# A graph attention layer on one core: the masks' counting row and the weight columns in PSUM

## The chip, the cores and the metric

The kernel runs on one core of a Trainium2 chip. The metric is the device time of one execution in microseconds (us). The engines are named as the profile names them: PE is TensorE (PEld its weight loads), DVE is VectorE, ACT is ScalarE, POOL is GpSimd, SP is SyncE, which only issues transfers here. SBUF and PSUM are the two on-chip memories; PE writes its results to PSUM, and POOL and the DMA engines work on SBUF.

## The reference

There are 50,000 nodes with 128 features, and 50,000 edges sorted by destination, each with 64 features. The layer is a graph attention with four heads of 32:

```
h = relu(layernorm(x))
node = h @ W_node.T             # 4 heads x 32
e    = edge_attr @ W_edge.T
att  = leaky(sum([node[src], node[dst], e] * a))          # per edge and head
m    = max(segment_max(att, dst), 0);  ex = exp(att - m[dst])
denom = segment_sum(ex, dst) + (edges - degree) * exp(-m)
out  = x + segment_sum((ex / denom[dst]) * node[src], dst)
```

## The kernel before

The nodes are cut into 500 units of 100 nodes (NT); a unit's edges fit into a window of 128 edges (P), one edge to a partition. Four units (GU) make a group, five groups (GB) a batch, so there are 125 steps in 25 batches. Each engine runs its own stream, a software pipeline written out by hand: at step t every engine calls, in a fixed order, the stages of the groups that are due, some of them many steps behind (v and the sums are worked out 15 and 16 steps behind the statistics). Semaphores alone hold the engines together.

What each engine does for a group:

- POOL gathers the source nodes' rows: four indirect DMAs (L747), one for each unit, which take their row numbers from the SBUF table idx. A gather's buffer xs is one of five, so it may start when ACT is done with the group five before it. Three groups are gathered ahead.
- SP loads the nodes, the edges and rel_row, and stores the output.
- DVE reads xs and xn for the layer norm (L862, L866), builds maskT for the destinations (L894), and negmean (L876). Once in a batch come the attention's steps on small tiles (L917 to L1055). For the group 15 steps back it builds mask (L884) and v (L902).
- ACT applies the layer norm's mean and the relu (L1122, L1126) and copies PE's results out of PSUM.
- PE turns the rows, multiplies them with the weights, and sums the weighted messages by destination (L1210, L1213) with mask as one factor and v as the other.

Once in a batch PE turns the finished weights (wrow) into columns (L1292, fifth step of a batch), and spreads the destinations' terms with 20 small matmuls (L1300, z3_done) in the same step. In the step after, DVE scales the columns into wcol (L1060). The lines that the change touches or that matter for it:

```
gp.indirect_dma_start(out=xs[...], in_=x, in_offset=bass.IndirectOffsetOnAxis(ap=idx[:, b, u:u + 1], axis=0))   # L747
nc.vector.tensor_tensor(mask[:, s.at % SHORT, :, :], node_iota[:, :].unsqueeze(1).broadcast_to([P, GU, NT]),    # L884
                        rel_col[:, bass.ds(s.value(GU), GU)].unsqueeze(2).broadcast_to([P, GU, NT]), ALU.is_equal)
nc.vector.tensor_tensor(v[...],                                                                               # L902
                        hs[:, b, us, 0:D].rearrange("p u (h j) -> p u h j", h=H),
                        wcol[:, b, us, :].unsqueeze(3).broadcast_to([P, GU, H, HD]), ALU.mult)
dve.wait_ge(w_T, s.turns(GB, 1, 1))                                                                           # L1059
nc.vector.tensor_tensor(wcol[:, b, :, :], pw_c, rstd[:, b, :, 0]..., ALU.mult).then_inc(w_col, 1)             # L1060
```

node_iota is the row 0 to 99 on every partition, rel_col each edge's destination within its unit, hs the projected source rows with their attention terms. mask and v are the two longest of DVE's frequent operations, and all of mask, v and their four inputs lie in SBUF. pw_c, the turned weights, lies in the PSUM bank p_z.

Of the kernel before, what the change touches and what calls it, by code (L numbers as in the profile page):

```python
# [370 lines left out]
def gat_layer(nc, x, src, dst, edge, w_node, w_edge, att, out):  # L371
# [10 lines left out]
    H = att.shape[0]  # L382
# [3 lines left out]
    P = 128  # L386
    NT = 100
    UNITS = N // NT
    GU = 4
    STEPS = UNITS // GU  # L390
    GB = 5
    BU = GU * GB
    BATCHES = STEPS // GB
    UH = BU * H
    LONG = 4 * GB
    BR = LONG // GB
    SHORT = 4
# [20 lines left out]
    with ctx:  # L418
        def sb(name, shape, dt=f32):
            return ctx.enter_context(nc.sbuf_tensor(name, shape, dt))  # L420

        def pb(name, shape, dt=f32):
            return ctx.enter_context(nc.psum_tensor(name, shape, dt))

        def sem(name):
            return ctx.enter_context(nc.semaphore(name))


        ident = sb("ident", [P, P])
        node_iota = sb("node_iota", [P, NT])  # L430
# [28 lines left out]
        mask = sb("mask", [P, SHORT, GU, NT])  # L459
        rel_row = sb("rel_row", [NT, GB, GU, P], bf16)  # L460
        maskT = sb("maskT", [NT, BR, BU, P], bf16)
        moments = sb("moments", [P, BR, BU, 2, 2, 3])
        wcol = sb("wcol", [P, BR, BU, H])
        rstd = sb("rstd", [P, BR, BU, 2])
        flags = sb("flags", [UH, BR, P + 1])

# [63 lines left out]
        wrow = sb("wrow", [UH, P])  # L530
# [4 lines left out]
        p_z = pb("p_z", [P, 512])  # L535
        p_h = pb("p_h", [P, 2, 512])
        p_out = pb("p_out", [P, GU, D])
        p_att = pb("p_att", [P, 2, 512])
# [5 lines left out]
        p_z3 = p_att[:, :, 2 * UH:5 * UH].rearrange("p b (u k h) -> p b u k h", u=BU, k=3)  # L544

        pz_T = p_att[0:UH, :, 0:P]
        pw_c = p_z[:, 0:UH].rearrange("p (u h) -> p u h", u=BU)


        dst_loaded, w_loaded = sem("dst_loaded"), sem("w_loaded")  # L550
# [6 lines left out]
        relbf_ready, rel_stored = sem("relbf_ready"), sem("rel_stored")  # L557
        rel_loaded = [sem(f"rel_loaded{i}") for i in range(GB)]
        rel_ready, srcf_ready, rel_turned, src_turned = sem("rel_ready"), sem("srcf_ready"), sem("rel_turned"), sem("src_turned")
        cols_ready = sem("cols_ready")  # L560
        att_blocks, w_products, w_ready = sem("att_blocks"), sem("w_products"), sem("w_ready")

        src_gathered = [sem(f"src_gathered{i}") for i in range(GB)]
# [15 lines left out]
        tgt_steps, tgt3_ready, z3_done = sem("tgt_steps"), sem("tgt3_ready"), sem("z3_done")  # L579
# [3 lines left out]
        sum_steps, wrow_ready, w_T, w_col = sem("sum_steps"), sem("wrow_ready"), sem("w_T"), sem("w_col")  # L583
# [20 lines left out]
        def within(s):  # L604

            return s.turn is not None or 0 <= s.at < STEPS

        def wait(engine, semaphore, value):

            if not isinstance(value, int) or value > 0:  # L610
                engine.wait_ge(semaphore, value)
# [150 lines left out]
        def _(dve):  # L762
# [43 lines left out]
            dve.wait_ge(src_turned, 1)  # L806
            nc.vector.tensor_copy(src_col[:, :], p_z[:, 0:UNITS]).then_inc(cols_ready, 1)
            dve.wait_ge(cols_ready, 1)
            for b in range(2):
                nc.vector.tensor_copy(idx[:, b, :], src_col[:, b * BU:(b + 1) * BU]).then_inc(idx_ready, 1)  # L810

# [7 lines left out]
            dve.wait_ge(rel_turned, 1)  # L819
            nc.vector.tensor_copy(rel_col[:, :], p_src[:, :, :].rearrange("p u e -> p (u e)")[:, 0:UNITS]).then_inc(cols_ready, 1)  # L820
            dve.wait_ge(cols_ready, 2)

            def edges_held(n):

                flat = dst_rel[:, :, :].rearrange("p c e -> p (c e)")  # L830
                if n == 0:
                    nc.vector.tensor_scalar(inside[:, :], flat, 0.0, 0.0, ALU.is_ge, ALU.add, accum_out=from_first[:, :]).then_inc(held_steps, 1)
                elif n == 1:
                    nc.vector.tensor_tensor(order[:, :, :], dst_rel[:, :, 1:P], dst_rel[:, :, 0:P - 1], ALU.is_lt).then_inc(held_steps, 1)
                elif n == 2:
                    dve.wait_ge(held_steps, 2)
                    nc.vector.tensor_scalar(inside[:, :], flat, float(NT), 0.0, ALU.is_ge, ALU.add, accum_out=past_last[:, :]).then_inc(held_steps, 1)
                elif n == 3:
                    nc.vector.tensor_reduce(inversions[:, :], order[:, :, :].rearrange("p c e -> p (c e)"), axis=AX.X, op=ALU.add).then_inc(held_steps, 1)
                elif n == 4:  # L840
                    dve.wait_ge(held_steps, 4)
                    nc.vector.tensor_tensor(held[:, :], from_first[:, :], past_last[:, :], ALU.subtract).then_inc(held_steps, 1)
                elif n == 5:
                    dve.wait_ge(held_steps, 5)
                    nc.vector.tensor_tensor(held[:, :], held[:, :], inversions[:, :], ALU.subtract).then_inc(held_ready, 1)
# [33 lines left out]
            def masks(s):  # L879

                wait(dve, sums_done, s.value(1, 1 - SHORT))
                nc.vector.tensor_tensor(mask[:, s.at % SHORT, :, :], node_iota[:, :].unsqueeze(1).broadcast_to([P, GU, NT]),  # L884
                                        rel_col[:, bass.ds(s.value(GU), GU)].unsqueeze(2).broadcast_to([P, GU, NT]),
                                        ALU.is_equal)

# [19 lines left out]
            def batch_of(s):  # L907
                return (s.at // GB) % BR, s.turns(GB)
# [148 lines left out]
            def weight_columns(s):  # L1057
                b, _ = batch_of(s)
                dve.wait_ge(w_T, s.turns(GB, 1, 1))  # L1059
                nc.vector.tensor_tensor(wcol[:, b, :, :], pw_c, rstd[:, b, :, 0].unsqueeze(2).broadcast_to([P, BU, H]),  # L1060
                                        ALU.mult).then_inc(w_col, 1)

            def step(t, at):
# [38 lines left out]
                if within(t + -WEIGHED):  # L1102
                    masks(t + -WEIGHED)
                for n in range(2 * GU + 1, 2 * GU + 6):
                    small_part(n)
                if weighing and g == 0:
                    weight_columns(t + -3 * GB)
# [62 lines left out]
        def _(pe):  # L1170
# [69 lines left out]
            def products(s):  # L1240

                b, us = place(s)
                pe.wait_ge(edge_T_sb, s.value(1, 1))

                wait(pe, diff_ready, s.turns(GB, 1, -1))
                for q in range(2):
                    u = us.start + 2 * q
                    last = nc.tensor.matmul(p_edge[:, b % 2, u:u + 2, :], efT[:, s.at % SHORT, q, :], w_edge2[:, :, :],  # L1248
                                            start=True, stop=True)
                last.then_inc(edge_done, 1)  # L1250
                pe.wait_ge(node_T_sb, s.value(1, 1))
                for i, u in enumerate(range(us.start, us.stop)):
                    last = nc.tensor.matmul(p_tgt[:, b % 2, u, :], rnT[:, s.at % SHORT, i, :], w_tgt[:, :], start=True, stop=True)  # L1253
                last.then_inc(tgt_done, 1)
# [14 lines left out]
            def step(t, at):  # L1269
                g = at % GB  # L1270
                closing = at >= GB and within(t + -GB + -g)
                ended = at >= 2 * GB and within(t + -2 * GB + -g)
                b = (at // GB - 1) % 2
                if t.turn is None and at == MULTIPLIED:

                    pe.wait_ge(held_ready, 1)
                    nc.tensor.matmul(p_z[0:1, 0:1], held[:, :], ones[0:UP, 0:1], start=True, stop=True).then_inc(held_summed, 1)

                    pe.wait_ge(rel_stored, 16)
                    pe.wait_ge(same_stored, 16 * H)  # L1280
                if ended and g == 1:

                    pe.wait_ge(z_ready, t.turns(GB, 1, -1))
                    nc.tensor.transpose(pz_T[:, 1 - b, :], z_l[:, :, :].rearrange("p u h -> p (u h)"), ident[:, :]).then_inc(z_T, 1)
                if ended and g == 4:

                    pe.wait_ge(wrow_ready, t.turns(GB, 1, -1))

                    if t.turn is None:
                        pe.wait_ge(holds_ready, 1)  # L1290
                    wait(pe, w_col, t.turns(GB, 1, -2))
                    nc.tensor.transpose(pw_c.rearrange("p u h -> p (u h)"), wrow[:, :], ident[0:UH, 0:UH]).then_inc(w_T, 1)  # L1292
                if within(t + -MULTIPLIED):
                    products(t + -MULTIPLIED)
                if closing and g == 4:

                    pe.wait_ge(tgt3_ready, t.turns(GB))
                    pe.wait_ge(maskT_ready, t.turns(GB, GB))
                    for u in range(BU):
                        last = nc.tensor.matmul(p_z3[:, b, u, :, :], maskT[:, (at // GB - 1) % BR, u, :], tgt3[:, u, :, :], start=True, stop=True)  # L1300
                    last.then_inc(z3_done, 1)
                if within(t + -SUMMED):
                    sums(t + -SUMMED)
                bank_of_h(t)
                if within(t + -TURNED):
                    transposes(t + -TURNED)

            pipeline(pe, step)

        windows.close()  # L1310
# [24 lines left out]
```

## Time and profile before

| what | value |
|---|---|
| three timed runs | 764.0, 771.59 and 768.02 us, median 768.02 |
| profiled execution | span 764.4 us from the first to the last instruction; no other time is listed for it, and its span lies at the lowest of the three runs |
| busy share of the span | PE 88%, DVE 78%, PEld 78%, ACT 76%, POOL 70% |
| granted clock of PE, mean | 0.949 |
| gathers (L747) | 500, the first starts at 36.6 us, the last at 706.8 us |

A batch takes about 27 us in the middle of the run. All engines are busy between 70 and 90%, so the shares alone do not say which of them sets the pace. Times in the rows are microseconds unless marked ns, and L-numbers are lines of the kernel before.

### The profile page before, as it was taken

The page shows a single profiled execution, that of the slowest core. Times are in us where ns is not written, and L with a number is a line of the kernel's source. Part 1 is how long each engine was busy: PE and PEld are TensorE (multiplying, and loading weights), DVE is VectorE, ACT ScalarE, POOL GpSimd, SP SyncE. Part 2 cuts the span into 40 slices and gives each one's busy share as a digit, 9 for nine tenths or more (in the row PEclk, how much of TensorE's full clock was granted, in tenths as well). Part 3 has the DMA queues.
Part 4 walks back from the last instruction along what each step waited for, and adds up shares of the span by engine and source line. Part 5 has one row for each costly group of instructions (what it writes and reads, how often), then busy time and mean ns, then how long its engine had stood idle before and what let it go on. Part 6 is the DMA issues. An engine that isn't in the chain of part 4 may idle for free.

```text
span 764.4 us, 22138 instructions
## 1 busy us (share of the span) xinstructions
PE 670.2 (88%) x5575; PEld 593.1 (78%) x5575; DVE 599.6 (78%) x2577; ACT 580.2 (76%) x1676; POOL 534.7 (70%) x521
## 2 busy tenths in 40 slices
PE   1117898999899989989989999989999999989987
PEld 1017888888788878878878988879888798878864
DVE  3234569897988987987988998789798888978893
ACT  0036988789789878878878998879898798879632
POOL 3577777777777777777777777777777777777000
PEclk9999988999999998989989999989999999999998
DMA  1446776567677667776667777767876757676133
GB/s 31 72 123 145 170 168 148 149 169 182 155 168 175 167 153 176 182 172 156 167 157 172 179 177 186 182 157 172 186 174 177 179 151 189 167 171 163 47 92 77
DMA packets 211713, 118.14 MB, mean 155 GB/s; under 512 B 86619, under 2 KB 203388, under 8 KB 211568
## 3 DMA queue, kind: packets, MB, share of 16 engines
q1 hardware_dynamic: 194672, 82.96, 43.9%
q0 software_dynamic: 16896, 33.58, 20.0%
q8 instruction: 51, 0.84, 0.5%
q14 instruction: 94, 0.77, 0.3%
HBM read 89.68 MB, written 26.76 MB: 152 GB/s over the span
## 4 chain that ended last, share of the span: by engine, by line
PE 36%; DMA 14%; issue 13%; POOL 12%; DVE 11%; ACT 9%; SPq 4%; POOLq 0%; ACTq 0%; DVEq 0%
POOL xs L747 11%; DMA xs<-in_x_dram,idx 9%; PE p_out L1210 8%; PE p_out L1213 7%; PE p_h L1230 7%; PE p_att L1253 4%; ACT rs L1122 3%; ACT rn L1126 3%; PE p_src L1261 3%; PE p_att L1248 2%; PE p_node L1266 2%; DVE moments L866 2%; PE p_h L1236 2%; DMA same_as_before_scratch<-hs 1%; DVE moments L862 1%
## 5 line engine op out<-in xcount | busy, mean ns | idle before, releaser
L747 POOL DMA_INDIRECT xs<-in_x_dram,idx x500 | 518.9, 1038 | 156.7 <-issue 144.6
L1122 ACT ACTIVATE rs<-xs,negmean 128x128 f32<-128x128 f32 x500 | 160.6, 399 | 137.4 <-DVE negmean L876 129.2
L862 DVE BATCH_NORM_STATS2 moments<-xs 128x6 f32<-128x128 f32 x500 | 134.2, 283 | 86.5 <-DMA xs<-in_x_dram,idx 79.3
L1213 PEld LDWEIGHTS p_out<-v,mask 128*100 128x100 f32 x944 | 123.4, 174 | 65.5 <-issue 64.7
L1126 ACT ACTIVATE rn<-xn,negmean 100x128 f32<-100x128 f32 x500 | 158.8, 394 | 0.0
L1230 PE MATMUL p_h<-w_h,rsT 128*128 128x132 f32 x1000 | 146.0, 293 | 8.9 <-ACT efT L1159 8.9
L1210 PE MATMUL p_out<-xn,ident 100*100 100x512 f32 x236 | 133.4, 648 | 18.5 <-ACT o L1145 18.1
L1230 PEld LDWEIGHTS p_h<-w_h,rsT 128*128 128x128 f32 x1000 | 133.3, 205 | 9.5 <-issue 9.3
L866 DVE BATCH_NORM_STATS2 moments<-xn 100x6 f32<-100x128 f32 x500 | 120.9, 275 | 12.6 <-DMA xn<-in_x_dram 12.5
L1213 PE MATMUL p_out<-v,mask 128*100 128x128 f32 x944 | 129.4, 282 | 0.0
L1253 PE MATMUL p_att<-w_tgt,rnT 128*100 128x4 f32 x1000 | 107.8, 231 | 0.0
L1253 PEld LDWEIGHTS p_att<-w_tgt,rnT 128*100 128x100 f32 x1000 | 100.4, 171 | 0.0
L1261 PE MATMUL p_src<-ident,rs 128*128 128x128 f32 x500 | 80.6, 287 | 9.0 <-ACT rs L1122 9.0
L902 DVE TENSOR_TENSOR v<-hs,wcol 128x512 f32<-128x512 f32 x125 | 84.9, 679 | 0.9
L1154 ACT COPY hs<-p_h 128x528 f32<-128x528 f32 x125 | 74.6, 597 | 14.3 <-PE p_h L1236 8.1
L1145 ACT COPY o<-p_out 100x512 f32<-100x512 f32 x118 | 67.6, 573 | 15.2 <-PE p_out L1213 15.2
L1162 ACT COPY rsT<-p_src 128x512 f32<-128x512 f32 x125 | 74.3, 594 | 0.0
L1248 PE MATMUL p_att<-w_edge,efT 128*128 128x8 f32 x500 | 68.6, 245 | 3.6 <-issue 3.0
L884 DVE TENSOR_TENSOR mask<-node_iota,rel_col 128x400 f32<-128x400 f32 x125 | 70.4, 563 | 1.4 <-PE p_src L1213 0.7
L1261 PEld LDWEIGHTS p_src<-ident,rs 128*128 128x128 f32 x500 | 63.7, 151 | 9.7 <-ACT rs L1122 9.4
L1248 PEld LDWEIGHTS p_att<-w_edge,efT 128*128 128x128 f32 x500 | 68.0, 197 | 4.1 <-issue 3.8
L1266 PE MATMUL p_node<-ident,rn 100*128 100x100 f32 x500 | 66.4, 256 | 0.1
(121 smaller groups left out, 760.7 us busy)
## 6 DMA issues: line engine op xcount, KB each, us to landing
xn<-in_x_dram SPq DMA_DIRECT2D x125, 200.0 KB
out_dram<-o SPq DMA_DIRECT2D x125, 200.0 KB
ef<-in_edge_attr_dram SPq DMA_DIRECT2D x500, 32.0 KB
rel_row<-relative_node_scratch SPq DMA_DIRECT2D x125, 100.0 KB
xs<-in_x_dram,idx POOLq DMA_INDIRECT x500
same_as_before_scratch<-hs SPq DMA_DIRECT2D x4, 252.0 KB
flags<-same_as_before_scratch SPq DMA_DIRECT2D x25, 40.3 KB
hs<-in_dst_dram SPq DMA_DIRECT2D x1, 195.3 KB
```

The lines of the kernel that those rows point to most:

```text
L747: gp.indirect_dma_start(out=xs[:, s.at % GB, i, :], out_offset=None, in_=x, in_offset=bass.IndirectOffsetOnAxis(ap=idx[:, b, u:u + 1], axis=0)
L862: nc.vector.bn_stats(flat[:, u, 0, :], xs[:, s.at % GB, i, :]).then_inc(stats_raw, 1)
L866: nc.vector.bn_stats(flat[0:NT, u, 1, :], xn[:, b, u, :]).then_inc(stats_raw, 1)
L902: nc.vector.tensor_tensor(v[:, s.at % SHORT, :, :].rearrange("p u (h j) -> p u h j", h=H), hs[:, b, us, 0:D].rearrange("p u (h j) -> p u h ...
L1122: last = nc.scalar.activation(rs[:, s.at % SHORT, i, :], xs[:, s.at % GB, i, :], ACT.Relu, scale=2.0, bias=negmean2[:, s.at % SHORT, i, 0:1])
L1126: last = nc.scalar.activation(rn[:, s.at % SHORT, i, :], xn[:, b, u, :], ACT.Relu, scale=2.0, bias=negmean2[0:NT, s.at % SHORT, i, 1:2])
L1210: nc.tensor.matmul(sums_bank[0:NT, :, :], ident[0:NT, 0:NT], xn[:, b, us, :], start=True, stop=False)
L1213: last = nc.tensor.matmul(sums_bank[0:NT, i, :], mask[:, s.at % SHORT, i, :], v[:, s.at % SHORT, i, :], start=False, stop=i == GU - 1)
L1230: last = nc.tensor.matmul(ph[:, i // 2, i % 2, :], rsT[:, s.at % SHORT, i, :], w_h[:, :], start=True, stop=True)
L1248: last = nc.tensor.matmul(p_edge[:, b % 2, u:u + 2, :], efT[:, s.at % SHORT, q, :], w_edge2[:, :, :], start=True, stop=True)
L1253: last = nc.tensor.matmul(p_tgt[:, b % 2, u, :], rnT[:, s.at % SHORT, i, :], w_tgt[:, :], start=True, stop=True)
L1261: last = nc.tensor.transpose(p_src[:, i, :], rs[:, s.at % SHORT, i, :], ident[:, :])
```

## The change

The row 0 to 99 is copied once into the PSUM bank p_z (iota_ps), and mask reads it there. wcol moves from SBUF into the same bank. The turned weights pw_c, which had that bank, move to the end of the attention bank p_att, which is double by batch; since PE writes the destinations' terms into that bank in the same step, DVE waits for those too (z3_done) before it reads pw_c. Nothing else moves: each engine's instructions keep their order.

```
-        wcol = sb("wcol", [P, BR, BU, H])
...
-        pw_c = p_z[:, 0:UH].rearrange("p (u h) -> p u h", u=BU)
+        pw_c = p_att[:, :, 5 * UH:6 * UH].rearrange("p b (u h) -> p b u h", u=BU)
+        wcol = p_z[:, 0:BR * UH].rearrange("p (b u h) -> p b u h", b=BR, u=BU)
+        iota_ps = p_z[:, BR * UH:BR * UH + NT]
...
             dve.wait_ge(cols_ready, 1)
+            nc.vector.tensor_copy(iota_ps, node_iota[:, :]).then_inc(iota_ready, 1)
             for b in range(2):
                 nc.vector.tensor_copy(idx[:, b, :], src_col[:, b * BU:(b + 1) * BU]).then_inc(idx_ready, 1)
...
+            dve.wait_ge(iota_ready, 1)
...
-                nc.vector.tensor_tensor(mask[:, s.at % SHORT, :, :], node_iota[:, :].unsqueeze(1).broadcast_to([P, GU, NT]),
+                nc.vector.tensor_tensor(mask[:, s.at % SHORT, :, :], iota_ps.unsqueeze(1).broadcast_to([P, GU, NT]),
...
                 dve.wait_ge(w_T, s.turns(GB, 1, 1))
-                nc.vector.tensor_tensor(wcol[:, b, :, :], pw_c, rstd[:, b, :, 0].unsqueeze(2).broadcast_to([P, BU, H]),
+                dve.wait_ge(z3_done, s.turns(GB, 1, 2) if s.turn is not None else min(s.turns(GB, 1, 2), BATCHES))
+                nc.vector.tensor_tensor(wcol[:, b, :, :], pw_c[:, (b + 1) % 2, :, :], rstd[:, b, :, 0].unsqueeze(2).broadcast_to([P, BU, H]),
...
-                    nc.tensor.transpose(pw_c.rearrange("p u h -> p (u h)"), wrow[:, :], ident[0:UH, 0:UH]).then_inc(w_T, 1)
+                    nc.tensor.transpose(pw_c[:, b, :, :].rearrange("p u h -> p (u h)"), wrow[:, :], ident[0:UH, 0:UH]).then_inc(w_T, 1)
```

On DVE, in the preparation, the new copy stands ahead of the two copies into idx, for which the first gathers wait. Of the changed kernel:

```order
L806 CAST hs<-hs 125x512 [waits src_win_loaded]
L808 CAST src_col<-p_z 128x500 [waits src_turned]
L810 COPY p_z<-node_iota 128x100 [waits cols_ready]
L812 COPY idx<-src_col 128x20 x2
L815 TENSOR_TENSOR hs<-hs,unit_node 125x512 [waits dst_win_loaded]
```

The first copy into idx has one instruction more ahead of it, and nothing else there has moved.

## Rows read from the trace of the kernel before

**Rows 1.** Waits of all engines: engine, line, releaser: us in total, times, longest.

```profile
POOL xs L747 <- issue: 144.6, 474, 0.3
ACT rs L1122 <- DVE negmean L876: 129.2, 58, 44.7
DVE moments L862 <- DMA xs<-in_x_dram,idx: 79.3, 53, 5.2
...
PE p_out L1210 <- ACT o L1145: 18.1, 16, 2.2
...
POOL xs L747 <- ACT rs L1122: 7.0, 23, 0.3
```

**Rows 2.** Groups of POOL, 36.0 to 123.6 us: busy us, mean ns | idle before.

```profile
L747 POOL DMA_INDIRECT xs<-in_x_dram,idx x70 | 66.7, 953 | 25.6 <-issue 20.4 <-DVE idx L810 4.6 <-ACT rs L1122 0.6
```

**Rows 3.** The same group, 123.6 to 708 us.

```profile
L747 POOL DMA_INDIRECT xs<-in_x_dram,idx x431 | 453.1, 1051 | 131.5 <-issue 124.4 <-ACT rs L1122 6.4 <-DVE idx L1096 0.6
```

**Rows 4.** Timeline, 128.4 to 131 us, POOL and DVE: start, us, what.

```profile
128.68 0.56 DVE L884 TENSOR_TENSOR mask<-node_iota,rel_col 128x400 f32<-128x400 f32 x1
128.74 2.24 POOL L747 DMA_INDIRECT xs<-in_x_dram,idx  x1 [0.30 <-issue]
...
129.50 0.66 DVE L902 TENSOR_TENSOR v<-hs,wcol 128x512 f32<-128x512 f32 x1
```

**Rows 5.** Timeline, 400 to 416 us: two gathers under v and without DVE work.

```profile
402.94 0.66 DVE L902 TENSOR_TENSOR v<-hs,wcol 128x512 f32<-128x512 f32 x1
...
403.12 1.29 POOL L747 DMA_INDIRECT xs<-in_x_dram,idx  x1 [0.30 <-issue]
...
407.21 0.94 POOL L747 DMA_INDIRECT xs<-in_x_dram,idx  x1 [0.30 <-issue]
```

**Rows 6.** Timeline, near 344 and near 611 us: gathers under operations that read PSUM.

```profile
344.39 0.95 POOL L747 DMA_INDIRECT xs<-in_x_dram,idx  x1 [0.31 <-issue]
344.42 0.22 DVE L985 TENSOR_TENSOR z_a<-z_src,p_att 128x80 f32<-128x80 f32 x1
...
611.46 0.23 DVE L1060 TENSOR_TENSOR wcol<-p_z,rstd 128x80 f32<-128x80 f32 x1
611.46 0.94 POOL L747 DMA_INDIRECT xs<-in_x_dram,idx  x1 [0.31 <-DVE idx L1096]
```

**Rows 7.** Groups of DVE, whole span: busy us, mean ns | idle before.

```profile
L902 DVE TENSOR_TENSOR v<-hs,wcol 128x512 f32<-128x512 f32 x125 | 84.9, 679 | 0.9
L884 DVE TENSOR_TENSOR mask<-node_iota,rel_col 128x400 f32<-128x400 f32 x125 | 70.4, 563 | 1.4 <-PE p_src L1213 0.7 <-PE p_out L1213 0.6
...
L986 DVE TENSOR_REDUCE z_tgt<-p_att 128x80 f32<-128x240 f32 x25 | 10.0, 401 | 0.0
...
L989 DVE TENSOR_TENSOR z_src<-z_a,z_tgt 128x80 f32<-128x80 f32 x25 | 5.7, 229 | 0.1
...
L985 DVE TENSOR_TENSOR z_a<-z_src,p_att 128x80 f32<-128x80 f32 x25 | 5.7, 227 | 0.3
...
L789 DVE COPY w_h<-p_h 128x132 f32<-128x132 f32 x1 | 0.3, 288 | 0.0
```

**Rows 8.** Busy time in three of PE's batches: us, PE, PEld, DVE, ACT, POOL, PEclk, DMA.

```profile
395.92:424.18 28.26, 27.82 (x225) 24.51 (x224) 24.64 (x112) 25.57 (x74) 21.68 (x22) 0.88 0.71 168
424.18:448.81 24.63, 24.63 (x224) 22.01 (x224) 22.52 (x97) 22.89 (x68) 19.14 (x19) 1.00 0.74 177
448.81:473.45 24.64, 24.64 (x224) 22.02 (x224) 21.36 (x90) 21.75 (x65) 19.15 (x19) 1.00 0.75 180
```

**Rows 9.** The same view, the steady part of the run in one stretch.

```profile
127.00:690.00 563.00, 539.56 (x4615) 478.74 (x4615) 482.53 (x2092) 477.77 (x1389) 436.42 (x416) 0.95 0.71 170
```

**Rows 10.** Timeline, 422.9 to 425.6 us: the weights' transpose, the z3 matmuls, wcol.

```profile
423.00 0.23 PE L1292 MATMUL p_z<-ident,wrow 80*128 80x80 f32 x1
...
424.18 0.64 PE L1300 MATMUL p_att<-tgt,maskT 100*128 100x12 bf16 x20
...
424.94 0.23 DVE L1060 TENSOR_TENSOR wcol<-p_z,rstd 128x80 f32<-128x80 f32 x1
```

More of the change, by code:

```diff
@@ L559, in gat_layer @@
         rel_ready, srcf_ready, rel_turned, src_turned = sem("rel_ready"), sem("srcf_ready"), sem("rel_turned"), sem("src_turned")
-        cols_ready = sem("cols_ready")
+        cols_ready, iota_ready = sem("cols_ready"), sem("iota_ready")
         att_blocks, w_products, w_ready = sem("att_blocks"), sem("w_products"), sem("w_ready")
```

## The prediction

> **What bounds the kernel now.** The shares of busy time put PE first (88%) and POOL last (70%), and they mislead. I read the waits next [rows 1]. ACT waits for DVE's negmean, DVE waits for gathered rows (79.3 us in 53 waits), PE waits for ACT: each engine waits for the one before it, and the row of waits leads to POOL. POOL's gathers wait for nothing. Their idle time is 144.6 us in 474 pieces put down to issue, which is 0.305 us each, and even the 23 pieces in which ACT's release came last are never longer than 0.3 us. So POOL issues one gather after the other from 36.6 us to the end of the last one near 708 us, and a batch of 20 gathers takes 20 x (duration + 0.305).
>
> Second, the gathers' duration by stretch. Up to 123.6 us, where DVE has built just one mask and one v, the mean is 953 ns [rows 2]; from there on, with a mask and a v in every step, it is 1051 ns [rows 3]. In batches: 20 x (0.953 + 0.305) = 25.2 us, and 20 x (1.051 + 0.305) = 27.1 us. The steady part confirms the second: 416 gathers in 563 us are 27.1 us for 20 [rows 9].
>
> Third, what stretches a gather. With DVE idle it takes 0.94 us [rows 5]. The gather at 403.12 began under a v that ended at 403.60 and itself ended at 404.41, 0.81 us after v. The longest one [rows 4] began at 128.74, under mask; DVE went on without a pause to the end of v at 130.16, and the gather ended at 130.98, 0.82 us after it. That repeats: of the 53 gathers that had a v running 0.13 us after their start, 51 ended 0.79 to 0.85 us after that v's end. A gather that begins under v or mask is therefore held until DVE is through, and then needs its last 0.82 us. What the two have in common is that both of their inputs lie in SBUF.
>
> **The change part by part.**
>
> *mask and v read one input from PSUM.* What holds a gather should be the second SBUF input: operations with one PSUM input and as early in a gather do not hold it. At 344.42 z_a (SBUF and PSUM) ran in the gather's first moments, which took 0.95 us, and at 611.46 wcol did, and the gather took 0.94 us [rows 6]; there are five such cases (two with z_a, three with wcol), all between 0.94 and 0.95 us. Then the later gathers fall back to about the early mean: 431 x (1.051 - 0.953) = 42.2 us. The early mean holds some of the small holds of other operations with two SBUF inputs (small tiles, 0.2 to 0.4 us each), which stay.
>
> The Trainium skill speaks against this step in "SBUF — State Buffer", section Who interferes with whom: it says that a tensor_tensor with both inputs in SBUF gets in the way of GpSimd's reads, and then adds, as inferred, that writing DMA descriptors needs the write side alone, so that tensor_tensor does not stall such a transfer. By that addition the saving would be nothing. The rows on the held gathers go against it, since both holding operations are tensor_tensor, and they agree with its first half.
>
> *What DVE pays to read PSUM.* The trace has no PSUM read of this length with a repeated operand, so I bound it. z_a with a PSUM input takes 227 ns and its twin of the same size with SBUF inputs 229 ns [rows 7]: no cost. A strided PSUM read of 240 elements takes 401 ns; the line through mask (400 elements, 563 ns) and v (512, 679 ns) gives 1.04 ns an element and 398 ns at 240, again no cost. From below I see no gain: neither mask nor v is longer than its size says, so DVE is not held by the gathers. The upper end is a PSUM read at half that pace, which is a rival below. I take zero. DVE's slack hides small costs: it is busy 482.5 of 563 us [rows 9], 23.2 us in a batch of 27.1, so 2 us remain in one of 25.2.
>
> The Trainium skill, "VectorE: DVE Perf Modes", in the section on the errata, gives a fixed cost of 58 cycles from SBUF and 120 from PSUM. My estimate from that page is 62 more cycles at 0.96 GHz, 65 ns for each of ten operations in a batch, 0.65 us. It would still fit into DVE's slack, and the twin of z_a shows none of it.
>
> *The new wait of wcol for z3_done.* Behind it on DVE stand that step's v and the next step's statistics; PE waits for v, ACT for negmean. In the trace the z3 matmuls had ended before wcol began in every one of the 24 batches that have both, by 0.1 to 4.6 us; the closest case is at 424.82 against 424.94 [rows 10]. So the wait costs nothing as long as PE does not fall further behind. If it does, wcol waits for PE at most from the end of the weights' transpose to the end of z3, 424.82 - 423.23 = 1.6 us [rows 10] (it already waits for the transpose), in a batch in which PE is the slow one anyway; v is wanted by PE a whole step later. Zero, and 1.6 us a batch at worst inside a case that is counted below.
>
> *The copy of the row.* One copy of 100 elements ahead of idx. The nearest is w_h's 132 elements, 288 ns [rows 7]; nothing hides it, since the first gather waits for idx. +0.3 us. wcol written to PSUM, 25 times 80 elements, I cost at nothing (z_a's reading side shows none, DVE has the slack).
>
> *What is late next.* PE. In two batches in a row it ran without a pause at clock 1.00 in 24.63 us [rows 8]; that is its floor, 0.5 us under POOL's new 25.2. ACT (477.8 of 563 us, 23.0 in a batch) and DVE (23.2) are below. But PE does not always have its full clock: the stretch before those two shows 0.88, over 28.26 us, and the steady part 0.95 [rows 9], which at 563 us is some 28 us lost, 1.35 us in a batch. The granted clock goes from its upper level, 2.4 GHz, to its lower one, 1.2 GHz, and back. In the steady part each fall came after PE had stood still, for 0.3 to 2.2 us at a time, waiting for wrow or for ACT's o; the waits for o alone are 18.1 us with 2.2 us as the longest [rows 1]. ACT is late there because DVE, and so the gather, is late. With faster gathers these pauses shrink, so I expect about half of the loss to stay: 24.63 + 0.7 = 25.3. Two engines that both need 25.2 to 25.3 will now and then wait for each other; I take 25.4 us for a batch.
>
> *The sum.* 431 gathers are 21.5 batches: 21.5 x (27.1 - 25.4) = 36.5 us, less 0.3, so 36. The 56 us behind the last gather, in which PE and DVE set the end, stay. The profiled span of 764.4 becomes 728. Its span equals the lowest of the three runs and lies 3.6 us under their median, so against the median I say 768 - 36 = 732.
>
> **The rivals.**
>
> *PE's clock takes the place.* All of the loss stays, PE needs 24.63 + 1.35 = 26.0 us: 21.5 x 1.1 = 24 us, time 744. For it: the clock would also fall after the pauses that remain at 25.2. Against it: the pauses come from the late supply.
>
> *The hold stays.* If any SBUF input of a long operation holds the gather, or if the hold is by length and not by place, nothing is gained: 768. For it: v still reads hs, and mask still reads rel_col, from SBUF, and the five unheld cases are short operations. Against it: short operations with two SBUF inputs did hold (7 of 11 cases of L989, of the same size as z_a), and the 156 gathers that began under DVE's bn_stats, with one input, took 0.95 us on the mean. The rule of the page whose addition is cited above ends here too.
>
> *Slower: repeated PSUM reads at half pace.* iota_ps is read four times over and each element of wcol 32 times in a row; if PSUM gave each element in two cycles, v would grow by 512 x 1.04 = 0.53 us and mask by 0.42, five of each 4.75 us a batch. DVE would need 23.2 + 4.75 = 28 us with nothing to spare; it becomes the bound as soon as the extra passes 2 us a batch, 0.2 us an operation, and costs time against before from 3.9 us on. 21.5 x 0.9 = 19 us on top, 787, or more with pauses. Against it: the strided PSUM read costs as much per element as SBUF does.
>
> **How the numbers follow.** Forecast 0.70 (726 to 740), clock 0.14, hold stays 0.10, slower 0.04, and 0.02 for what I have not seen. The predicted time is the forecast's. The low end is the full gathers' saving and the lowest run: 768 - 42 - 4 = 722. The high end takes in the clock rival with the runs' spread, 744 + 6 = 750. About 1% is what a measurement of this kernel can tell from no change. Faster by over 1%: 0.70 + 0.14 + 0.01 = 0.85; within 1%: 0.10; slower by over 1%: 0.05.
>
> **What would show it.** Right: the gathers' mean after 123 us near 0.95 us, with none that ends 0.82 us after a v; POOL's idle pieces still near 0.305 us, or first real waits for ACT; batches of 25.2 to 25.5 us; mask and v within 20 ns of 563 and 679; no waits of wcol for PE beyond a few us in all; PE's clock above 0.95. Wrong: gathers still at 1.05 (the hold is not what I say), mask or v longer by 0.2 us or more (PSUM reads), or gathers at 0.95 with POOL now waiting for ACT, and PE without pauses at a low clock.

## The result and the profile after

The changed kernel takes 736.63 us in the median of four runs (734.2 to 744.2), the kernel before 766.11 in the same comparison (764.0 to 771.59): 29.5 us less, ratio 0.962 with a 95% interval of 0.957 to 0.966. The profiled execution is the slowest of the four, 744.2 us with a span of 742.5, so the two traces differ by 22 us where the medians differ by 29.5.

Lines are now those of the changed kernel: the gathers are L748, mask L887, v L905, wcol L1064, the weights' transpose L1296, z3 L1304. First the gathers from 123.6 us on, which answer to [rows 3] (busy us, mean ns | idle before):

```profile
L748 POOL DMA_INDIRECT xs<-in_x_dram,idx x432 | 412.7, 955 | 137.9 <-issue 124.5 <-ACT rs L1126 12.5 <-DVE idx L1100 0.9
```

The mean fell from 1051 to 955 ns, which is what the early gathers had before mask and v came in [rows 2]. Of the gathers that began while a v was already running, with at least 0.2 us of it to go, 51 of 51 took over 1.0 us before; now none of 47 does, they take 940 to 947 ns. Under mask it was 30 of 32 before and is none of 33 now. (The prediction's count goes by what runs 0.13 us after a gather's start, and so takes in gathers that began up to 0.12 us ahead of a v; these went either way before.) One of the free ones in the timeline (start, us, what), against [rows 5]:

```profile
343.18 0.67 DVE L905 TENSOR_TENSOR v<-hs,p_z 128x512 f32<-128x512 f32 x1
343.36 0.94 POOL L748 DMA_INDIRECT xs<-in_x_dram,idx  x1 [0.30 <-issue]
```

The gather begins under a v that runs on for another half microsecond, and takes the same 0.94 us as one with DVE idle. DVE pays nothing for it, as the groups show against [rows 7] (the last is the copy of the row):

```profile
L905 DVE TENSOR_TENSOR v<-hs,p_z 128x512 f32<-128x512 f32 x125 | 84.2, 674 | 0.9
L887 DVE TENSOR_TENSOR mask<-p_z,rel_col 128x400 f32<-128x400 f32 x125 | 70.2, 562 | 1.5 <-PE p_out L1217 0.7 <-PE p_src L1217 0.6
...
L1064 DVE TENSOR_TENSOR p_z<-p_att,rstd 128x80 f32<-128x80 f32 x25 | 6.0, 241 | 2.2 <-PE p_att L1304 1.7 <-issue 0.2
...
L810 DVE COPY p_z<-node_iota 128x100 f32<-128x100 f32 x1 | 0.3, 266 | 0.0
```

POOL's last gather ends at 673.6 us in place of 707.7, 34 us earlier, although this run's end came only 22 us earlier. The rest is held back further down, as the waits show (engine, line, releaser: us in total, times, longest), against [rows 1]:

```profile
POOL xs L748 <- issue: 144.7, 474, 0.4
ACT rs L1126 <- DVE negmean L879: 104.0, 47, 45.6
...
DVE moments L869 <- DMA xn<-in_x_dram: 34.5, 27, 5.8
DVE moments L865 <- DMA xs<-in_x_dram,idx: 32.5, 17, 5.6
...
POOL xs L748 <- ACT rs L1126: 12.5, 21, 2.0
...
DVE moments L865 <- issue: 11.1, 4, 4.1
...
PE p_att L1296 <- issue: 7.3, 3, 2.7
...
PE p_out L1214 <- ACT o L1149: 4.6, 5, 1.4
...
DVE p_z L1064 <- PE p_att L1304: 1.7, 2, 1.2
```

DVE waited 79.3 us for gathered rows before, now 32.5; PE waited 18.1 us for ACT's copy of the sums, now 4.6. POOL waits for ACT for the first time, up to 2.0 us. DVE reads a group's rows about 4 us behind its last gather before the change. Now this lag is about as short until the loop's first turn, and it rises behind each turn of the loop (5.5 to 8.4, 8.9 to 10.7 and 12.2 to 14.4 us), to 11 to 14 us at the end of the run: the rows lie ready, and the others are late. DVE's waits for xn grew from 12.5 to 34.5 us; in SP's code those loads stand behind stores that wait for ACT's copies of the sums, but why the waits grew is not shown. The chain of work says which engine is late. Between 250 and 300 us it is PE from end to end, with one hole (start, us, what):

```profile
275.44 0.44 PE p_src L1265 x4
275.87 0.34 PE p_node L1270 x4
276.22 2.07 issue
278.59 0.58 PE p_att L1252 x4
```

The hole stands ahead of the first PE instruction of a turn of the loop of 20 steps. What fills it is the loop's branch on PE's queue (shown as PEldq; xcount: ns min/median/max, then the first and the last start), taken back three times and left once:

```profile
L599 PEldq COMPARE_BRANCH  x4: 83/3999/4369, 274.3 to 590.1; - x4
```

Leaving costs 0.08 us, going back 3.77, 4.37 and 4.24, of which PE's queued work covers the first part. Each time PE's transpose of wrow starts 0.26 us after the branch has ended, and wrow had been ready for 2.3 to 3.8 us by then, so the hole waits for the branch and not for DVE. And the granted clock falls behind the hole (columns as in [rows 8]; hole, then two stretches behind it, then the steady part):

```profile
276.00:278.40 2.40, 0.33 (x4) 0.14 (x2) 2.30 (x11) 1.46 (x5) 1.79 (x3) 1.00 0.47 123
279.28:286.10 6.82, 6.82 (x46) 5.69 (x46) 6.79 (x36) 5.24 (x15) 5.29 (x6) 0.50 0.68 157
286.20:302.10 15.90, 15.90 (x138) 14.33 (x136) 13.09 (x53) 14.95 (x44) 11.94 (x14) 1.00 0.78 177
...
127.00:690.00 563.00, 550.83 (x4791) 490.19 (x4790) 503.58 (x2192) 500.28 (x1452) 409.81 (x429) 0.97 0.74 176
```

For 6.8 us PE runs without a pause at 0.50, its lower level. The Trainium skill, "Runtime: NRT & Kernel Launch", section Instruction fetch mechanics, says that a taken branch whose target lies outside the part of the code at hand has to wait for that code to be fetched. The 3.8 to 4.4 us of PE's three branches back, against 0.08 us for the one that falls through, agree with it.

DVE pauses at the turns too, not in its branch but 1.0 to 1.1 us behind its start: 4.06, 3.09 and 3.44 us, nearly all of the row of L865 and issue above. The first lies at 268.1 to 272.2 us, and PE's chain runs on through it without a hole.

So PE's batches (from a batch's first transposes to the next batch's) take 24.6 us wherever nothing happens, 12 of the 19 in the steady part, and 29.4 to 30.6 us in the three where the loop turns. Two more, of 29.2 and 28.5 us, have no turn in them: PE waited there for ACT's copy of the sums (1.45 us up to 225.5; 0.79 and 1.03 us up to 511.4 and 518.0), with 6.8 and 3.4 us at 0.50 beside these waits. The mean is 25.98 us. Of the 25.5 us that the 19 batches take beyond 24.64 each, 16.4 lie in the three with a turn and 8.3 in these two. POOL needs 25.2 for 20 gathers, 25.5 with its waits. PE is the bound now. All this is read from the slowest of the four executions; the median one is 7.6 us shorter, so its batches lose less.

### The profile page after: what moved, and what is told of

The parts are those of the page before. It is cut to its first block, busy times and chain, and to the rows that moved or that the text cites. A ratio compares the mean times of both kernels' runs of the same rounds, so it can differ in the third digit from the quotient of the medians.

```text
span 742.5 us, 22145 instructions
## 1 busy us (share of the span) xinstructions
PE 659.2 (89%) x5575; PEld 584.2 (79%) x5575; DVE 598.1 (81%) x2578; ACT 580.8 (78%) x1676; POOL 493.4 (66%) x521
## 4 chain that ended last, share of the span: by engine, by line
PE 48%; SPq 19%; DMA 11%; issue 8%; DVE 8%; ACT 3%; POOL 2%; ACTq 0%; DVEq 0%; POOLq 0%
PE p_out L1214 10%; PE p_out L1217 9%; PE p_h L1234 9%; SPq L649 7%; PE p_att L1257 6%; PE p_src L1265 4%; DMA xs<-in_x_dram,idx 4%; PE p_att L1252 3%; SPq L646 3%; PE p_node L1270 3%; DMA xn<-in_x_dram 2%; SPq L636 2%; PE p_h L1240 2%; SPq L708 2%; SPq L655 2%
## 5 line engine op out<-in xcount | busy, mean ns | idle before, releaser
L748 POOL DMA_INDIRECT xs<-in_x_dram,idx x500 | 477.7, 955 | 163.8 <-issue 144.7
L1217 PEld LDWEIGHTS p_out<-v,mask 128*100 128x100 f32 x944 | 121.5, 172 | 65.0 <-issue 64.4
L865 DVE BATCH_NORM_STATS2 moments<-xs 128x6 f32<-128x128 f32 x500 | 133.6, 282 | 43.6 <-DMA xs<-in_x_dram,idx 32.5
L1234 PE MATMUL p_h<-w_h,rsT 128*128 128x132 f32 x1000 | 143.6, 290 | 9.6 <-ACT efT L1163 9.6
L869 DVE BATCH_NORM_STATS2 moments<-xn 100x6 f32<-100x128 f32 x500 | 121.5, 277 | 35.0 <-DMA xn<-in_x_dram 34.5
L1234 PEld LDWEIGHTS p_h<-w_h,rsT 128*128 128x128 f32 x1000 | 130.9, 202 | 10.2 <-issue 10.2
L1217 PE MATMUL p_out<-v,mask 128*100 128x128 f32 x944 | 127.3, 279 | 0.0
L1265 PE MATMUL p_src<-ident,rs 128*128 128x128 f32 x500 | 79.1, 283 | 9.0 <-ACT rs L1126 9.0
L905 DVE TENSOR_TENSOR v<-hs,p_z 128x512 f32<-128x512 f32 x125 | 84.2, 674 | 0.9
L887 DVE TENSOR_TENSOR mask<-p_z,rel_col 128x400 f32<-128x400 f32 x125 | 70.2, 562 | 1.5 <-PE p_out L1217 0.7
```

Source lines behind the costliest of these rows:

```text
L748: gp.indirect_dma_start(out=xs[:, s.at % GB, i, :], out_offset=None, in_=x, in_offset=bass.IndirectOffsetOnAxis(ap=idx[:, b, u:u + 1], axis=0)
L865: nc.vector.bn_stats(flat[:, u, 0, :], xs[:, s.at % GB, i, :]).then_inc(stats_raw, 1)
L869: nc.vector.bn_stats(flat[0:NT, u, 1, :], xn[:, b, u, :]).then_inc(stats_raw, 1)
L1217: last = nc.tensor.matmul(sums_bank[0:NT, i, :], mask[:, s.at % SHORT, i, :], v[:, s.at % SHORT, i, :], start=False, stop=i == GU - 1)
L1234: last = nc.tensor.matmul(ph[:, i // 2, i % 2, :], rsT[:, s.at % SHORT, i, :], w_h[:, :], start=True, stop=True)
L1265: last = nc.tensor.transpose(p_src[:, i, :], rs[:, s.at % SHORT, i, :], ident[:, :])
```

## The experiments

The theory: a gather is held by a DVE operation with two SBUF inputs; POOL set the pace; now PE does, with its loop turns. Rivals: the gain comes from the moved transpose or its wait; only one of the two operations matters, or their length does; POOL still sets the pace and the loop's turns are harmless.

**The row alone in PSUM.** Against the changed kernel:

```
+        wcol = sb("wcol", [P, BR, BU, H])
-        wcol = p_z[:, 0:BR * UH].rearrange("p (b u h) -> p b u h", b=BR, u=BU)
```

> The changed kernel with wcol back in SBUF: mask reads PSUM, v again two SBUF inputs. If an operation with two SBUF inputs holds the gathers (theory), v still holds them and mask does not: gathers' mean after 123 us near 1.03 us, a batch 20 x 1.335 = 26.7 us, 0.4 us less than before, so 21.5 x 0.4 = 9 us saved, 753 to 762 us; gathers with v in their first moments still end 0.82 us after v. If one PSUM input in either operation does all of it (rival), 737. If the gain comes from the moved transpose and its wait, 737 too.

Measured: 746.35 us, ratio 0.974 (0.970 to 0.977). The gathers:

```profile
L748 POOL DMA_INDIRECT xs<-in_x_dram,idx x432 | 432.7, 1002 | 131.8 <-issue 123.2 <-ACT rs L1126 7.9 <-DVE idx L1100 0.6
```

By the prediction's count, v holds them as before (58 of 64), mask not at all (0 of 32). The theory's kind is right; its size was not, and the time is 7 us under the expected range. I had given mask 20 ns of the mean, and it is worth 49. I had shared out the time by overlap, and so charged a gather that is held through mask and then v to v. The gathers that began under a mask with at least 0.2 us to go show the difference: their mean is 1457 ns before and 946 here, where mask lets them go at once.

**The columns alone in PSUM.** Against the changed kernel:

```
-                nc.vector.tensor_tensor(mask[...], iota_ps.unsqueeze(1).broadcast_to([P, GU, NT]),
+                nc.vector.tensor_tensor(mask[...], node_iota[:, :].unsqueeze(1).broadcast_to([P, GU, NT]),
```

> The changed kernel with the mask's row back in SBUF: v reads PSUM, mask two SBUF inputs. Theory: mask alone holds; it is shorter, and the chain of mask and v without a pause is broken: gathers' mean near 0.985 us, a batch of POOL's 25.8 us, under PE's 26.0 in the changed kernel, so nearly the whole gain: 737 to 743 us. If the two operations count alike (rival), half the gain: 751.

Measured: 743.86 us, ratio 0.969 (0.966 to 0.972).

```profile
L748 POOL DMA_INDIRECT xs<-in_x_dram,idx x432 | 429.0, 993 | 131.7 <-issue 124.4 <-ACT rs L1126 7.0 <-DVE idx L1100 0.3
```

Now mask holds (24 of 38) and v does not (0 of 46). 993 ns is 8 above the expected mean, and the time 1 us above the expected range. In the gathers' mean the two halves count about alike, as the rival had it, and nearly add up: 49 and 58 ns apart, 96 together (gathers that were held through mask and v gain from either half). In the time they do not: 20 and 23 us apart, 29.5 together. With one half done POOL still sets the pace, its idle pieces are 0.3 us at most in both runs; with both done PE's limit cuts the gain.

**Both back in SBUF, all else as changed.** The two edits above together: what stays is the transpose in the attention bank, the wait for z3 and the copy.

> The changed kernel with the row and wcol both read from SBUF; the transposed weights still lie in the attention bank, with the wait for z3_done, and the extra copy is made. Theory: no gain, gathers at 1.05 us, ratio to before 0.99 to 1.01. If moving the transpose or its wait brings the gain (rival), the ratio is 0.96.

Measured: 765.6 us, ratio 0.999 (0.995 to 1.002).

```profile
L748 POOL DMA_INDIRECT xs<-in_x_dram,idx x430 | 453.5, 1055 | 131.1 <-issue 125.9 <-ACT rs L1126 5.2
```

The holds are back, the gain is gone. The first rival falls. The wait and the copy cost nothing that can be measured here, where POOL would cover a wait of DVE's; in the changed kernel that wait is the 1.7 us above. Length falls too: mask and v have the same shapes here as in the changed kernel, and durations within 5 ns (563 and 679 against 562 and 674).

**The changed kernel with one turn of the loop.**

```
-LOOP = 20
+LOOP = 80
```

> The changed kernel with a loop body of 80 steps in place of 20, so that the loop's one turn takes no branch back. In the changed kernel's trace PE's branch back takes 4.0 to 4.4 us three times, PE stands still 2.1 to 2.7 us each time, and the clock falls to half for 3.4 to 6.8 us behind it: 7.3 us of pauses and some 8.5 us of lost clock. If PE sets the pace now (theory), most of it comes back, as far as POOL's 25.2 us a batch allow: 8 to 13 us under the changed kernel, 724 to 730 us. If POOL still sets the pace (rival), 735 to 738.

Measured: 726.89 us, ratio 0.948 (0.945 to 0.951), 9.7 us under the changed kernel and, with the version without a loop below, the fastest here that computes the whole layer. POOL's waits, and PE's branch:

```profile
POOL xs L748 <- issue: 149.1, 489, 0.3
...
POOL xs L748 <- ACT rs L1126: 2.4, 8, 0.3
```

```profile
L599 PEldq COMPARE_BRANCH  x1: 81/81/81, 575.0 to 575.0; - x1
```

(The 4.0 us of the expectation is the median that counts the branch out of the loop too; PE's shortest branch back took 3.8.) The hole is gone, and so are DVE's pauses at the turns; the edit takes away both at once. PE's mean batch is 25.36 us, and POOL waits for nothing again, its idle pieces are all 0.3 us: POOL is back as the bound.

**The kernel before with one turn of the loop.** The same edit to the kernel before.

> The kernel before with a loop body of 80 steps. There PE's branch back takes up to 3.8 us too. If POOL sets the pace before the change (theory), the time PE loses at the loop's turns is covered, and the time stays: 760 to 768 us. If the turns cost their time whatever sets the pace (rival), it falls by the same 10 us as in the changed kernel: 756.

Measured: 770.02 us, ratio 1.004 (1.000 to 1.008). The median lies 2 us above the expected range, and nothing is gained: the loop's turns cost time only once POOL does not cover them. The gathers up to 660 us run at 1061 ns, and POOL's row is

```profile
POOL xs L747 <- issue: 152.2, 499, 0.3
```

**Three gathers in place of four, changed kernel and kernel before.** From the sixth group on, the last unit of each group is not gathered, so these two kernels do not compute the layer; the work of the other engines stays.

```
-                for i, u in enumerate(range(us.start, us.stop)):
+                for i, u in enumerate(range(us.start, us.stop if s.turn is None and s.at < GB else us.stop - 1)):
                     gp.indirect_dma_start(...)
...
-                dve.wait_ge(src_gathered[s.at % GB], s.turns(GB, 16 * GU, 16 * GU))
+                dve.wait_ge(src_gathered[s.at % GB], s.turns(GB, 16 * (GU - 1), 16 * GU))
```

> The changed kernel, but from the sixth group on only three of a group's four gathers are made, the fourth unit keeps the rows of an earlier group. POOL then needs 15 x 1.26 = 19 us a batch. If PE sets the pace after the change (theory), next to nothing is gained: 728 to 737 us. If POOL still does (rival), up to 6.3 us a batch until PE's 24.6: 722 or less.

> The kernel before with the same gathers left out: POOL needs 15 x 1.356 = 20.3 us a batch, with the holds as before. If POOL's pace alone made it slow (theory), it falls to where the changed kernel is, 728 to 740 us. If the holds hurt in another way, such as through DVE, it stays above 750.

Measured: 730.89 us (ratio 0.954, 0.949 to 0.960) from the changed kernel and 732.09 us (0.957, 0.951 to 0.963) from the kernel before. A quarter of POOL's work less is worth about 6 us after the change and 33 us before it, and both end within 1.2 us of each other. After the change, with three gathers, POOL spends its time waiting:

```profile
POOL xs L748 <- ACT rs L1126: 130.8, 79, 5.8
```

In the kernel before, v still held every gather that came under it (17 of 17), at a mean of 1084 ns over all gathers, and it did not matter: the holds cost through POOL's pace, not through DVE.

**The changed kernel without a loop.** All steps written out, so that no branch and no register arithmetic are left.

```
-            for t in range(head):
-                step(Step(None, t), t)
-            with engine.Fori(0, turns) as turn:
-                for t in range(head, head + LOOP):
-                    step(Step(turn, t), t)
-            for t in range(head + turns * LOOP, last):
+            for t in range(last):
                 step(Step(None, t), t)
```

> The changed kernel written out without a loop: no branch at all, and no register arithmetic for the waits. If the branch back was the loss (theory), it equals the version with one turn, 724 to 729 us, since POOL's pace is the bound there; if register work counted as well, some us less.

Measured: 727.21 us (ratio 0.951, 0.946 to 0.955), the same as with one turn: the turns were the loss. POOL sets the pace in both, so the equal times alone do not clear the register work:

```profile
POOL xs L743 <- issue: 148.5, 487, 0.3
```

PE's shortest batches do: they are 24.64 us here, without registers, and 24.64 in the runs with a loop.

**One turn and three gathers.** The changed kernel with both of these edits; it too leaves a quarter of the gathers out.

> The changed kernel with the loop of one turn and, from the sixth group on, three gathers in place of four (the fourth unit keeps earlier rows). In the version with one turn alone POOL's idle pieces are all 0.305 us again, so POOL sets the pace there. If so (theory), relieving it as well lets PE run at its 24.63 us a batch: up to 21.5 x (25.3 - 24.7) = 13 us under 727, that is 714 to 722 us. If PE is already the bound there (rival), 725 to 729.

Measured: 709.94 us (ratio 0.926, 0.921 to 0.932), 17 us under the version with one turn, 4 us more than I had allowed and 4 us under the expected range. The columns are those of [rows 9]:

```profile
127.00:640.00 513.00, 513.00 (x4598) 457.87 (x4598) 480.63 (x2097) 481.34 (x1390) 296.57 (x311) 0.99 0.70 173
```

PE is busy in 513.00 of 513.00 us, nearly all at its upper level, and its batches are 24.6 us without exception from the fifth on. That is the floor that PE sets. Against the three gathers with the loop of 20 steps (730.9), the turns of the loop, with all that follows from them, cost 21 us where nothing else is in PE's way.

## Why the prediction came out as it did

- **POOL as the bound before** was right. Its idle pieces said so, and the left-out gathers showed it (33 us).
- **What holds a gather** was right: two SBUF inputs in mask and v. Each operation alone, and both back in SBUF, tell it from the other parts of the change. The saving on the later gathers was expected as 98 ns each and is 96. On the Trainium skill's "SBUF — State Buffer", section Who interferes with whom, the runs side with its rule that two SBUF inputs get in the way of GpSimd's reads, and against the inference that follows it there, by which tensor_tensor would not stall these transfers: 51 of 51 gathers that began under v were held.
- **No cost of the PSUM reads** was right: 674 and 562 ns against 679 and 563. The 65 ns an operation that I had estimated from the Trainium skill's "VectorE: DVE Perf Modes", in its section on the errata, do not show, and the slower rival with repeated reads at half pace is out.
- **The wait for z3** was right: 1.7 us in two waits. **The copy** was expected at 0.3 us and took 0.266.
- **PE's batch was the term that was mis-sized.** I took 25.3 us for PE and 25.4 for the batch. In the profiled execution, the slowest, PE's mean is 25.98, the 26.0 of the clock rival, and that execution's 744.2 us are the rival's 744. For the median, 29.5 us over 21.5 batches give 25.7 us for a batch (an estimate), between the two. The 36 us expected became 29.5. The reason given failed with it: I put all of PE's pauses, and so the falls of its clock, down to the late supply, which would go with the holds. Most of the waits for ACT's copy did go (18.1 to 4.6 us), but three of the pauses are PE's own branch back, 2.1 to 2.7 us each with up to 6.8 us at the lower level behind them. The branch is in the trace of the kernel before too, 3.8 us at its longest, with 4.1 us of PE's idle time ahead of the weights' transpose put down to issue in two pieces; POOL's pace covered them there:

```profile
L598 PEldq COMPARE_BRANCH  x4: 82/3542/3822, 279.3 to 603.1; - x4
PE p_z L1292 <- issue: 4.1, 2, 2.1
```

I read that idle time as waits for wrow. In both pieces wrow had been ready for over 2 us when the branch ended.

- POOL needs 25.2 us for a batch, as forecast, and takes 25.5 with its waits, but PE's batches were longer, so the forecast's "25.2 to 25.5 us" holds for the engine that stopped being the bound.

What stays open: no run keeps PE's pause at a turn and takes DVE's away, or the other way round, so that PE's is the one that costs rests on its chain and not on an experiment. Of the 21 us, the trace with three gathers and the loop of 20 steps places 6.0 us in PE's three holes and, as an estimate from 3.4 us at 0.50 behind each, 5.1 us in the clock; the rest is not placed. Why PE still waited for ACT's copy in the two long batches without a turn is open too.

## What to carry to other kernels

Look for the engine whose idle pieces are all the same short length: it waits for nothing, and it sets the pace, whatever its busy share. If that is POOL with indirect gathers, look at what DVE runs in a gather's first moments, and bring one input of the long two-input operations to PSUM if there is room; the operations themselves cost the same here. Before counting the whole gain, look for what the old bound covered on the next engine (here a loop's branch back on PE), because it begins to cost as soon as the old bound is gone.

## What the runs showed of the hardware that was not expected

PE's branch back to the start of a loop body of 20 steps took 3.8 to 4.4 us in the changed kernel; on the other engines' queues the same branch shows 0.04 to 0.07 us. DVE pauses all the same, 3.1 to 4.1 us put down to issue right behind each turn; the four versions with one turn or without a loop have no such pause. PE without a pause stayed near its upper level all through (0.99 over 513 us), where the kernel before, with pauses, had 0.95.
